# ScalarE takes some signs of the attention score blocks at other places in its stream

## What was changed

Before the exponential of block n, ScalarE now takes the signs listed in `SIGNS_AT[n]`; numbers from 16 on are blocks of the next round. The sign of block 14 moves from ahead of exponential 13 to ahead of 12, that of block 15 from ahead of 14 to ahead of 13, and that of the next round's block 0 from behind exponential 15 to ahead of it. The sign of block 4 moves from ahead of exponential 3 to behind it, still ahead of the queries' move. All others stay, and no operation is added or removed.

```diff
+SIGNS_AT = [(n + 1,) for n in range(BLOCKS)]
+SIGNS_AT[12:16] = [(13, 14), (15,), (), (16,)]
+SIGNS_AT[3] = ()
+SIGNS_LATER = (3,)
...
-                    def signs(n):
-                        v, h = n // 2, n % 2
+                    def signs(it, n):
+                        v, h, odd = n // 2, n % 2, it % 2
...
-                    signs(0)
+                    if it == 0:
+                        signs(it, 0)
                     for n in range(BLOCKS):
                         i, h = ORDER[n // 2], n % 2
                         w = S - i * P
-                        if n + 1 < BLOCKS:
-                            signs(n + 1)
+                        for m in SIGNS_AT[n]:
+                            if m < BLOCKS:
+                                signs(it, m)
+                            elif it + 1 < PAIRS * B:
+                                signs(it + 1, m - BLOCKS)
                         act.wait_ge(masked_ready, it * BLOCKS + n + 1 + SCORE_CREDIT)
                         nc.scalar.activation(masked[...], masked[...], ACT.Exp, ...)
+                        if n in SIGNS_LATER:
+                            signs(it, n + 1)
                         if n == QUERY_TAKEN_AT and not (last and b == B - 1):
                             take_queries(it + 1, 1 - odd)
```

## The computation

```python
scores = jnp.einsum('nbsd,nbSd->nbsS', K, Q) / jnp.sqrt(jnp.float32(d))
scores = jnp.triu(scores)
scores = jnp.where(scores == 0, jnp.finfo(jnp.float32).min, scores)
attn = jax.nn.softmax(scores, axis=-1)
v_down = jnp.einsum('nbss,nbsd->nbsd', attn, inp_down)
...
x = x + s * silu(ffn(xn))      # ffn: product-key lookup of experts
```

## Where the time went without the edit

| what | value |
|---|---|
| median of 3 runs | 2808.35 us (2807.75 to 2811.53) |
| the profiled execution's own time | 2808.25 us |
| its span | 2806.5 us |
| busy, PE / PEld / DVE / ACT / POOL | 81 / 57 / 85 / 48 / 15 % |
| mean granted TensorE clock | 0.918 of full speed |
| 94 to 950 us (the 32 rounds): busy PE / DVE / ACT | 657.84 / 645.83 / 696.26 us |

### Its profile

The page is one execution under the profiler, slowest core; times in us unless marked ns, Lnnn a source line. Parts: engine busy times, 40 slices in busy tenths (PEclk is TensorE's granted clock), DMA queues, the critical chain, the costliest instruction groups (busy, mean ns, idle before and its releaser), DMA issues.

```text
span 2806.5 us, 49926 instructions
## 1 busy us (share of the span) xinstructions
PE 2274.9 (81%) x16736; PEld 1587.0 (57%) x16736; DVE 2372.4 (85%) x10660; ACT 1350.6 (48%) x2225; POOL 428.0 (15%) x398
## 2 busy tenths in 40 slices
PE   5877777877778419898898898898988988988979
PEld 3333333333333217677676776776876867767757
DVE  4777777777777699999999999999998999999981
ACT  2888888788888503423424334234234243342341
POOL 0000000000000012131231221211312312212121
PEclk9999999899998759999899998998998999999979
DMA  5000000000010000000000000000000000000000
GB/s 162 1 4 4 1 4 5 1 5 5 1 64 1 4 1 2 9 1 9 9 1 9 9 2 9 9 1 9 1 9 9 1 9 9 2 9 9 2 9 4
DMA packets 36332, 28.88 MB, mean 10 GB/s; under 512 B 22256, under 2 KB 35568, under 8 KB 35824
## 3 DMA queue, kind: packets, MB, share of 16 engines
q1 hardware_dynamic: 36080, 25.73, 3.0%
HBM read 21.53 MB, written 4.19 MB: 9 GB/s over the span
## 4 chain that ended last, share of the span: by engine, by line
DVE 55%; PE 27%; ACT 7%; issue 6%; DVEq 3%; DMA 1%; SPq 0%; POOL 0%; ACTq 0%; POOLq 0%
DVE hot_p L790 9%; DVE masked L629 7%; PE pair L1032 7%; PE pair L1017 6%; DVE hot_w L794 5%; PE pair L909 5%; DVE best_at L680 4%; DVE sc L682 4%; DVE best_at L686 3%; PE pair L1066 3%; DVE hot_f L788 3%; ACT sign L419 3%; PE pair L936 2%; DVE best L678 2%; DVE best L684 2%
## 5 line engine op out<-in xcount | busy, mean ns | idle before, releaser
L489 ACT ACTIVATE chunks<-pair 128x512 f32<-128x512 f32 x256 | 152.8, 597 | 850.2 <-PE pair L1017 850.1
L1032 PE MATMUL pair<-wup_sb,chunks 128*128 128x256 f32 x2048 | 496.6, 386 | 44.6 <-POOL chunks L367 24.4
L1017 PE MATMUL pair<-xnT,wdT 128*128 128x256 f32 x2048 | 488.0, 381 | 0.0
L936 PE MATMUL pair<-qT,gates 64*128 64x512 f32 (+3 forms) x1536 | 342.8, 552 | 165.5 <-DVE low_now L629 164.0
L1032 PEld LDWEIGHTS pair<-wup_sb,chunks 128*128 128x128 f32 x2048 | 390.8, 193 | 130.3 <-POOL chunks L367 37.6
L434 ACT ACTIVATE masked<-masked,low_now 128x768 f32<-128x768 f32 (+7 forms) x512 | 395.4, 772 | 127.4 <-DVE low_now L629 122.6
L629 DVE CUSTOM_DVE_ANT_0 masked<-pair,sign 128x768 f32<-128x768 f32 (+7 forms) x512 | 388.3, 758 | 69.0 <-issue 2.4
L1017 PEld LDWEIGHTS pair<-xnT,wdT 128*128 128x128 f32 x2048 | 385.4, 191 | 64.0 <-issue 15.5
L473 ACT ACTIVATE gates<-pair 128x512 f32<-128x512 f32 x256 | 270.8, 1058 | 267.8 <-PE pair L1004 267.6
L1004 PE MATMUL pair<-hot_w,hot_p 80*128 80x32 f16 x8192 | 253.6, 181 | 165.7 <-DVE hot_w L794 164.7
L1004 PEld LDWEIGHTS pair<-hot_w,hot_p 80*128 80x128 f16 x8192 | 237.7, 100 | 248.2 <-DVE hot_w L794 215.8
(11 more groups left out here) (117 smaller groups left out, 2940.6 us busy)
## 6 DMA issues: line engine op xcount, KB each, us to landing
gates<-in_L_attn_inputs_dram SPq DMA_DIRECT2D x4, 1024.0 KB, 9.7
wup_sb<-in_L_ffn_W_down_dram SPq DMA_DIRECT2D x1, 4096.0 KB, 18.5
wup_sb<-in_L_ffn_W_up_dram SPq DMA_DIRECT2D x1, 4096.0 KB, 13.4
x_in<-in_L_attn_inputs_dram SPq DMA_DIRECT2D x16, 256.0 KB, 2.7
out_dram<-y SPq DMA_DIRECT2D x16, 256.0 KB, 2.2
wvu_sb<-in_L_attn_WV_up_dram SPq DMA_DIRECT2D x1, 1024.0 KB, 18.6
wvd_sb<-in_L_attn_WV_down_dram SPq DMA_DIRECT2D x2, 512.0 KB, 18.5
wqk<-in_L_attn_WQ_dram SPq DMA_DIRECT2D x16, 64.0 KB, 2.1
```

Source lines behind the costliest of these rows:

```text
L936: last = nc.tensor.matmul(pair[k][:, c + at:c + at + m], kT[h * D:(h + 1) * D, odd, i * P:(i + 1) * P], qT[h * D:(h + 1) * D, odd, i * P + ...
L1017: last = nc.tensor.matmul(pair[2][:, at:at + GT], wdT[:, c, f, :], xnT[:, c, bass.ds(g * GT, GT)], start=(c == 0), stop=(c == NC - 1))
L1032: last = nc.tensor.matmul(pair[3][:, j * 512:j * 512 + E], gated[:, s % 2, f % UNIT, j * P:(j + 1) * P], wup_sb[:, f, :], start=(f == 0), ...
```

## Measured

New time over old: 0.9976, so close to no change.

The changed kernel takes 2798.28 us (median of 17 runs, 2795.4 to 2804.16) beside 2805.57 us for the kernel before (17 runs): a ratio of 0.9976, 95% interval 0.9969 to 0.9984. It is faster, by 7 us, where 29 us were forecast; the forecast range ended at 2797 us.

What follows compares the result with a forecast made beforehand. Within rounds, a relay between VectorE and ScalarE, each waiting in turn, was taken as the path. Quick hand-overs gain 32 us, pair changes and the last round lose about 2: net about 29 us, forecast 2780 us, range 2768 to 2797.

Steps and rivals of the forecast that it cites:

- the next round's first sign could come about 1.9 us earlier: At hand-overs with quick first scores: sign 0 ahead of exponential 15 lets VectorE follow near 452.6 instead of 454.47.
- 1.6 us net of the later sign 4: Per quick hand-over inside a pair: 1.9 us gained less 0.3 us for sign 4 behind exponential 3.
- some 20 quick, 4 slow: Of 24 hand-overs inside a pair, some 20 with quick scores give 32 us, the 4 slow ones about nothing.
- a change of pair gains about nil: At the changes of pair VectorE waits for exponential 15; these 7 and the last round lose about 2 us.
- The price of the later sign 4: Sign 4 behind exponential 3: queries and key projection come about 0.3 us later in each of 32 rounds.
- If most first scores run at the slow rate, or the early sign holds exponential 15 back: Strongest way to the other side: gain vanishes, 32 x 0.3 us remains, 2818 us; chance of slower 0.04.

## Review

### Why the prediction was wrong: the gain was there, and the lower clock took most of it

Here a round is the work on two heads and one batch, and four rounds with the same heads make a pair; its first scores are TensorE's products for the first of eight row blocks. Signs and exponentials are ScalarE's, numbered by block, 0 to 15; the change also moves sign 4 behind exponential 3 ("the later sign 4"). A hand-over is the passage from one round to the next, and a change of pair one where the heads change. Scores of 1.99 us are called quick, those of over 2.4 us slow.

- **The main cause.** The kernel became 7 us faster (2798.28 against 2805.57 us, ratio 0.9976) and not 29, because TensorE ran the first scores of most rounds at 1.2 GHz instead of 2.4. After the change 23 of 31 first scores took 3.4 to 3.8 us; before it, 20 of 31 took 1.99. With TensorE kept busy in three waits of each round by products that are thrown away, the granted clock was 1.00 over 800 us of rounds in both kernels; the changed kernel then took 2753.02 us and the kernel before 2793.52. At one and the same clock the change is worth 40 us. In the changed kernel the fills took the stretch of rounds from 850.8 to 808.7 us, 42 us; that is what the lower clock had cost it. In the kernel before they took it from 855.4 to 848.0 us.
- **That the next round's first sign could come about 1.9 us earlier, and 1.6 us net of the later sign 4, was right where the scores were quick.** There the way from first to third scores fell from 9.21 to 7.50 us, and with the fills a round inside a pair fell from 27.4 to 25.8 us. With all 24 hand-overs inside the pairs quick, 24 x 1.6 = 38 us, near the 40 measured.
- **The step that failed was the count: "some 20 quick, 4 slow" hand-overs inside a pair.** It was too high for the kernel before already, where 20 of all 31 first scores were quick, but only 16 of these 24; and it was taken over for the kernel after, where only 8 of the 24 were. A slow one there took 8.8 to 8.9 us to the third scores, in three cases 9.6 to 9.8, so little or nothing less than the 9.21 of a quick one before, and the later sign 4 takes back what is left: most such rounds last 27.3 to 27.8 us, as long as before. The 8 quick ones gained 8 x 1.6 = 13 us.
- **That a change of pair gains about nil held only at the higher clock.** With the three waits filled, the seven rounds that end in a change of pair took 191.9 us in the changed kernel and 191.0 in the kernel before. Without fills they took 203.2 and 191.7: at these places the change lost 11 us. There VectorE needs exponential 15 before it goes on, and that stood behind a sign waiting for slow scores; VectorE was idle for 3.0 to 3.5 us, and it took 10.05 to 10.54 us from first to third scores. With the sign put back behind that exponential at the seven changes of pair alone, they took 8.2 to 8.4 us; the kernel still took 2799.7 us, as 14 key projections now ran slow. In the profiled executions the 24 rounds inside pairs gained 16 us, the seven others lost 11, and some 5 us remained.
- **The price of the later sign 4, about 0.3 us in a round, was nearly right.** With it back in place, and the waits ahead of the first scores filled, an undisturbed round took 25.42 us instead of 25.77, so the price is 0.35 us; the kernel took 2769.57 us instead of 2786.81, the rest going with fewer slow projections.
- **"If most first scores run at the slow rate, or the early sign holds exponential 15 back" had been named as the way to a slower kernel, at 2818 us.** Both conditions came true, the second at the changes of pair, but not that time: most slow rounds inside a pair lasted no longer than before, and what the quick ones gained outweighed the changes of pair.
- **What stays open.** Ahead of the first scores TensorE's waits are the same in both kernels (0.92 and 1.98 us, with the same products between), and yet the clock mostly held before and mostly fell after. Other waits of a round did change: ahead of the key projections it is 1.43 us instead of 1.08 in most rounds. With the waits ahead of the first scores filled, 19 key projections were slow behind 1.43 us, and with sign 4 put back as well 12 were, behind 1.08 us. The Trainium skill, "TensorE: Matmul & The Clock Gate", Part 1, ties the clock to recent activity; that the slow stretch goes away when the waits are filled agrees. Why the same wait ahead of the first scores is followed by the lower clock in one round and not in another, the runs do not show.

### What to carry to other kernels

When a relay between VectorE and ScalarE gets shorter, count again which waits of TensorE sit in it and at what clock the work behind them will run; the shares of quick and slow products in the old trace do not carry over. To see what a reordering is worth, compare both orders with TensorE's waits filled: here the difference was 40 us, where it was 7 without. And an operation put earlier in a fixed stream holds back all behind it when its own input comes late.

### What the runs showed of the hardware

The slow stretch is not bound to one place. With the wait ahead of the first scores filled, it turned up behind the next wait, of 1.43 us, as 19 key projections of 5.1 to 5.4 us instead of 3.70; with that one and a third wait filled as well, none was left behind the first round, and the granted clock was 1.00 over 800 us. Rounds inside a pair of the changed kernel came mostly in two lengths, near 25.8 us when every product ran at 2.4 GHz and near 27.4 us when one group ran at 1.2. So a gain at one place can leave the kernel's time where it was: with the next round's sign back behind exponential 15 at the changes of pair, 1.7 us or more were won at each, and the kernel took 2799.7 us for 2798.28.
